# Attention and routed experts on one core: TensorE works on two slots at a time, with a new opening

### What is the reference?

```python
xn = layernorm(layernorm(x)) * gamma + beta
q, (k, v) = xn @ w_q, split(ctx @ w_kv)               # 16 heads of 64
attn = softmax(q * 64**-0.5 @ k.T)
x = x + tanh(g_xattn) * tanh(gate) * ((attn @ v) @ w_out + b_out)
z = layernorm(x)
top_v, top_i = top_k(z @ gate_w.T + gate_b, 2)
h = (z @ w0[e].T + b0[e]) * silu(z @ w1[e].T + b1[e])  # for the experts e of a token
x = x + tanh(g_ffn) * sum(softmax(top_v) * (h @ w2[e].T + b2[e]))
```

### What does the change do?

The slots are taken in twos ("duo", half 0 with s = 0, 1 and half 1 with s = 2, 3). PE runs scores, scores, values, values, transposes, a projection, transposes, a projection; what uses `pj` for the batch before follows the projection directly. The probabilities lie in a ring of 12 slots instead of 8, transposes and values lag further behind the scores. ACT and DVE take their work in a new order. V of pairs 0 and 1, which stood in the opening, is projected in half 1 of pair 0 of the first turn; V of the other pairs is projected in odd pairs, as before. The double layer norm is done in one, by var * (1 + eps) + eps * eps. In the opening the weights are split in a first part, which the first pair needs, and the rest, which GpSimd does; gamma and beta are loaded earlier. The loops over turns 1 and 2 are written out.

```diff
-DRAIN = [(0, 0), (0, 1), (0, 2), (0, 3), (1, 0), (1, 1), (1, 2)]
+RING = 3 * SLOTS
+UNITS = B * PAIRS
+DRAIN = [(0, 0), (0, 1), (1, 0), (1, 1)]
+def turned(u, half):
+    v = u - 2 + half
+    return [v * SLOTS + kc for kc in ((2, 3), (0, 1))[half] if 0 <= v < UNITS]
+def valued(u, half):
+    v = u - 2
+    return [v * SLOTS + kc for kc in ((0, 1), (2, 3))[half] if 0 <= v < UNITS]
+FIRST = {"k": P, "q": P, "v": 2 * P}
-PJ_FIRST = [("xT", 0), ("xT", 1), ("K",), ("Q",), ("V", 0), ("V", 1)]
+PJ_FIRST = [("xT", 0), ("xT", 1), ("K",), ("Q",)]
+def v_pair(k, first):
+    if first and k == 0:
+        return 0
+    return (k + 1) % PAIRS if k % 2 else None
...
 # sync: gamma and beta ahead of the context and the weights
             sp.dma_start(z[:, :, :], x_v[:, 0]).then_inc(ld_x, 16)
+            sp.dma_start(gam[:, :], ln_gamma).then_inc(ld_affine, 16)
+            sp.dma_start(bet[:, :], ln_beta).then_inc(ld_affine, 16)
...
 # gpsimd: the rest of the low parts of the weights
             inv_std(0)
-            inv_std(1)
-            for m, n, c in ((2, "q", 0), (2, "q", 1), (3, "v", 1)):
-                pool.wait_ge(w_hi, m)
-                nc.gpsimd.tensor_tensor(wl[n][:, c, :], ...)
+            for n in "kqv":
+                pool.wait_ge(w_hi[n], 2)
+                width = (INNER - FIRST[n]) // 2
+                for c in range(DC):
+                    for at in (FIRST[n], FIRST[n] + width):
+                        nc.gpsimd.tensor_tensor(wl[n][:, c, at:at + width], ...).then_inc(w_rest[n], 1)
...
 # scalar
+            def duo(i, k, half, main=True, first=False, last_turn=False):
...
+                if main:
+                    exponent(k, s, n)
+                if half == 1 and valued(u, half):
+                    act.wait_ge(d_done, (u - 2) * SLOTS + SLOTS)
...
+                    nc.scalar.copy(oT[:, (k - 2) % PAIRS, :], ops[:, :]).then_inc(o_evac, 1)
+                if turns:
+                    put_probT(turns[0])
+                if main:
+                    exponent(k, s + 1, n + 1)
+                if ahead and half == 0:
+                    hi_k(pj_at(i, k, ("K",)), (k + 1) % 2)
+                if ahead and half == 1 and v_pair(k, first) is not None:
+                    put_v(pj_at(i, k, ("V", 0)), 0, v_pair(k, first) % 4)
...
+                if turns:
+                    put_probT(turns[1])
+                if ahead and half == 0:
+                    hi_q(pj_at(i, k, ("Q",)), (k + 1) % 2)
+                if ahead and half == 1 and v_pair(k, first) is not None:
+                    put_v(pj_at(i, k, ("V", 1)), 1, v_pair(k, first) % 4)
...
 # vector
+                if main:
+                    largest(s, n)
+                if 0 < n <= UNITS * SLOTS:
+                    inverse(n - 1)
+                if main:
+                    largest(s + 1, n + 1)
+                if turns:
+                    put_probT(turns[0])
+                if main:
+                    inverse(n)
+                if ahead and half == 0:
+                    lo_k(u + 1, (k + 1) % 2)
+                if main:
+                    after(i, k, s, first, last_turn)
+                if turns:
+                    put_probT(turns[1])
+                if ahead and half == 0:
+                    lo_q(u + 1, (k + 1) % 2)
+                if main:
+                    after(i, k, s + 1, first, last_turn)
...
 # tensor
+                if main:
...
+                    for s in (2 * half, 2 * half + 1):
+                        scores(k, s, u * SLOTS + s)
+                for g in valued(u, half):
+                    values(g)
+                turns = turned(u, half)
+                for m, s in enumerate((2 * half, 2 * half + 1)):
+                    if turns:
+                        turn_over(turns[m])
+                    if main and not (last_turn and k == PAIRS - 1):
+                        ahead_of(i, k, s, first)
...
+                    if main and not first:
+                        for use in POST.get((k, s), []):
+                            post(i, k, use)
...
-            with pe.Fori(1, B - 1) as i:
+            for i in range(1, B - 1):
                 turn(i)
```

More of the change, by code:

```diff
@@ L108, in pj_uses @@
                 order.append((k, ("Q",)))
-            if s >= 2 and k % 2 and ahead:
+            if s >= 2 and v_pair(k, not post) is not None and ahead:
                 order.append((k, ("V", s - 2)))
@@ L155, in ln_at @@
     if isinstance(i, int) and i == 0:
-        return 2 + which
+        return 1
     if isinstance(i, int) and i >= B - 1:
-        return 4 + 3 * (B - 2) + i - (B - 1)
-    return i * 3 + (1 + which)
+        return 2 * (B - 1) + i - (B - 1)
+    return i * 2 + which
 def wait(eng, sem, value):
@@ L343, in build @@
         z_v = z_dram[0:T, :].rearrange("(b t p) d -> p b t d", b=B, p=P)
-        raw = {n: prob[:, *RAW_AT[n]].rearrange("p a b -> p (a b)").rearrange("p (c n) -> p c n", c=DC) for n in "kqv"}
+        raw = {n: prob[:, at:at + 2].rearrange("p r h s -> p (r h s)").rearrange("p (c n) -> p c n", c=DC)
+               for n, at in (("k", 8), ("q", 10), ("v", 6))}
         def hrows(h):
@@ L523, in turn @@
                         inv_std(ln_at(i, 0))
-                    if g == 5 and not last_turn:
+                    if g == 10 and not first:
                         inv_std(ln_at(i, 1))
-                    if g == 10 and not first:
-                        inv_std(ln_at(i, 2))
                     if 0 <= g - PUT_AT < QC * TOPK and not first:
@@ L539, in _ @@
             turn(0, first=True)
-            with pool.Fori(1, B - 1) as i:
+            for i in range(1, B - 1):
                 turn(i)
@@ L650, in exp_gap, with exponent, put_probT @@
                 nc.scalar.activation(e_gap[:, :], gap[:, :], ACT.Exp).then_inc(e_gap_ok, 1)
-            def slot(i, k, s, main=True, first=False, last_turn=False):
-                g = k * SLOTS + s
-                n = i * TURN_SLOTS + g
-                ahead = main and not (last_turn and k == PAIRS - 1)
[L656 to L661, removed]
+            def exponent(k, s, n):
+                act.wait_ge(max_done, n + 1)
+                for h in range(2):
+                    e = nc.scalar.activation(prob[:, n % RING, h, :], sc[:, s % 2, h, :], ACT.Exp,
+                                             bias=nmax[:, n % 8, h:h + 1], scale=1.0, accum_out=ssum[:, n % 8, h:h + 1])
+                e.then_inc(exp_done, 1)
+            def put_probT(g):
+                act.wait_ge(t_ready[0], g + 1)
+                wait(act, d_done, g - 1)
+                nc.scalar.copy(probT[:, g % 2, 0, :], tps[0][:, :]).then_inc(t_evac[0], 1)
+            def duo(i, k, half, main=True, first=False, last_turn=False):
+                u = i * PAIRS + k
+                s = 2 * half
+                n = u * SLOTS + s
+                turns = turned(u, half)
+                ahead = main and not (last_turn and k == PAIRS - 1)
+                if main:
+                    exponent(k, s, n)
+                if half == 1 and valued(u, half):
+                    act.wait_ge(d_done, (u - 2) * SLOTS + SLOTS)
                     if k == 2 and main and not first:
@@ L672, in slot @@
                     nc.scalar.copy(x_hi[:, :, :], xn[:, :, :]).then_inc(bs_hi, 1)
[L673 to L688, removed]
+                if main and not first:
+                    for use in POST.get((k, s + 1), []):
                         post(i, k, use)
-                    if (k, s) == EXP_AT:
-                        exp_gap(i)
             def turn(i, first=False, last_turn=False):
                 for k in range(PAIRS):
-                    for s in range(SLOTS):
-                        slot(i, k, s, first=first, last_turn=last_turn)
+                    for half in range(2):
+                        duo(i, k, half, first=first, last_turn=last_turn)
             hi_k(2, 0)
+            high_w_first("v")
+            high_w_rest("v")
             hi_q(3, 0, first_ps[3])
-            for half in range(2):
-                put_v(4 + half, half, 0, first_ps[4 + half])
+            act.wait_ge(ld_small, 16 * 6)
+            nc.scalar.activation(tg[:, :], gates[:, :], ACT.Tanh).then_inc(tanh_done, 1)
             turn(0, first=True)
-            with act.Fori(1, B - 1) as i:
+            for i in range(1, B - 1):
                 turn(i)
             turn(B - 1, last_turn=True)
-            for k, s in DRAIN:
-                slot(B, k, s, main=False)
+            for k, half in DRAIN:
+                duo(B, k, half, main=False)
             def silu_of(t):
@@ L1019, in put_tiles, with largest, inverse, put_probT @@
                 dve.wait_ge(tok_ok, 3 * m + 3)
[L1021 to L1043, removed]
+            def largest(s, n):
+                dve.wait_ge(sc_ready, n + 1)
+                nc.vector.tensor_reduce(nmax[:, n % 8, :], sc[:, s % 2, :, :], axis=AX.X, op=ALU.max,
+                                        negate=True).then_inc(max_done, 1)
```

(120 more changed lines are left out.)

118 lines of the change are left out of this document (46 added, 72 removed).

### What did one profiled run look like?

The page is one execution under the profiler, slowest core; times in us unless marked ns, Lnnn a source line. Parts: engine busy times, 40 slices in busy tenths (PEclk is TensorE's granted clock), DMA queues, the critical chain, the costliest instruction groups (busy, mean ns, idle before and its releaser), DMA issues.

```text
span 941.1 us, 14461 instructions
## 1 busy us (share of the span) xinstructions
PE 831.3 (88%) x4494; PEld 567.5 (60%) x4495; DVE 598.2 (64%) x1073; ACT 488.1 (52%) x992; POOL 540.8 (57%) x440
## 2 busy tenths in 40 slices
PE   1799999999999999999999999988777978787873
PEld 1566666676666566665666666466655766665662
DVE  5575665756666665576554667557794576777672
ACT  4365665535456544646653556525554454555451
POOL 5354444425357533437542546635688798888883
PEclk9799999999999999999999999999997899999898
DMA  6200001001003000100000002758222222222222
GB/s 246 46 1 1 1 24 45 1 1 46 1 1 68 2 1 23 45 1 1 2 1 23 23 1 96 223 217 305 61 33 30 37 42 35 33 34 39 39 34 23
DMA packets 24108, 44.36 MB, mean 47 GB/s; under 512 B 4176, under 2 KB 18896, under 8 KB 23024
## 3 DMA queue, kind: packets, MB, share of 16 engines
q1 hardware_dynamic: 15408, 33.05, 10.7%
q0 software_dynamic: 8640, 10.53, 7.3%
HBM read 33.83 MB, written 9.73 MB: 46 GB/s over the span
## 4 chain that ended last, share of the span: by engine, by line
PE 72%; issue 8%; POOL 7%; DMA 5%; DVE 4%; ACT 1%; SPq 1%; POOLq 1%; DVEq 0%; ACTq 0%
PE proj L1171 16%; PE attn_out L1231 12%; PE trans L1277 11%; PE scores L1247 11%; PE scores L1171 7%; PE proj L1208 5%; PE attn_out L1367 4%; DMA xg<-z_dram,idx 2%; POOL out_x L572 2%; DMA out_x<-yw,idx_add 2%; POOL prob L494 1%; POOL table_dram L506 1%; DVE wu_lo L801 1%; DMA gw<-in_gate_wT 1%; POOL idx_add L566 1%
## 5 line engine op out<-in xcount | busy, mean ns | idle before, releaser
L494 POOL TENSOR_TENSOR prob<-prob,rsum 128x1024 f32<-128x1024 f32 x128 | 242.5, 1895 | 298.4 <-DVE rsum L1028 298.1
L684 ACT ACTIVATE prob<-scores,nmax 128x512 f32<-128x512 f32 x256 | 175.3, 696 | 20.3 <-DVE nmax L1031 19.7
L1031 DVE TENSOR_REDUCE nmax<-scores 128x2 f32<-128x1024 f32 x128 | 155.9, 1218 | 20.4 <-PE scores L1247 19.7
L1231 PE MATMUL attn_out<-probT,v_sb 128*64 128x512 f32 x512 | 137.9, 617 | 0.0
L1277 PE MATMUL trans<-ident,prob 128*128 128x128 f32 x1024 | 135.3, 275 | 2.3 <-POOL prob L494 1.3
L1277 PEld LDWEIGHTS trans<-ident,prob 128*128 128x128 f32 x1024 | 116.7, 142 | 25.0 <-issue 8.8
L1171 PE MATMUL scores<-wu_hi,xT_hi 128*128 128x512 f32 x156 | 74.5, 477 | 52.9 <-issue 45.0
L1041 DVE COPY probT<-trans 128x512 f32<-128x512 f32 x128 | 87.5, 684 | 41.4 <-PE trans L1277 41.4
L676 ACT COPY probT<-trans 128x512 f32<-128x512 f32 x128 | 75.4, 589 | 33.2 <-PE trans L1277 33.1
L572 POOL DMA_INDIRECT out_x<-yw,idx_add x39 | 65.7, 1683 | 39.9 <-issue 13.3
L801 DVE TENSOR_TENSOR wu_lo<-we,wu_hi 128x1408 fp32r<-128x1408 f32 (+2 forms) x39 | 86.1, 2208 | 1.0 <-issue 1.0
(11 more groups left out here) (194 smaller groups left out, 1570.4 us busy)
## 6 DMA issues: line engine op xcount, KB each, us to landing
we<-in_w_exp SPq DMA_DIRECT2D x8, 1536.0 KB, 7.5
we<-in_b_exp SPq DMA_DIRECT2D x8, 640.0 KB, 9.2
z<-in_x SPq DMA_DIRECT2D x4, 512.0 KB, 6.3
ctx_raw<-in_ctxT SPq DMA_DIRECT2D x4, 512.0 KB, 5.7
prob<-in_w_kv SPq DMA_DIRECT2D x2, 1024.0 KB, 10.0
x_res<-in_x SPq DMA_DIRECT2D x4, 512.0 KB, 7.9
out_x<-x_res SPq DMA_DIRECT2D x4, 512.0 KB, 3.0
z_dram<-z SPq DMA_DIRECT2D x4, 512.0 KB, 2.9
```

The source lines that it names most:

```text
L494: nc.gpsimd.tensor_tensor(pv, pv, rsum[:, r, :].unsqueeze(2).broadcast_to([P, 2, S]), ALU.mult).then_inc(p_ready, 1)
L684: e = nc.scalar.activation(prob[:, k % 2, h, s, :], sc[:, s % 2, h, :], ACT.Exp, bias=nmax[:, r, h:h + 1], scale=1.0, accum_out=ssum[:, r, ...
L1031: nc.vector.tensor_reduce(nmax[:, r, :], sc[:, s % 2, :, :], axis=AX.X, op=ALU.max, negate=True).then_inc(max_done, 1)
L1231: last = nc.tensor.matmul(ops[hrows(h), :], v_sb[:, ring, kc, hrows(h)], probT[:, at, h, :], start=kc == 0, stop=kc == QC - 1)
```

### How long did it take before?

| | us |
|---|---|
| median of three runs | 943.36 |
| the profiled execution's own time | 942.76 |
| its span in the profile | 941.1 |
| PE busy | 831.3 (88%) |
| DVE busy | 598.2 (64%) |
| POOL busy | 540.8 (57%) |
| ACT busy | 488.1 (52%) |

### What did the forecast say?

TensorE was taken to bound the attention stage, busy 199.51 of 200 us. The terms summed as 943 - 32 + 34 + 12 + 24 - 11 = 970 us, shaded to 956, range 925 to 978.

### Did it help?

Run time went up by 5.4%.

| | before | after |
|---|---|---|
| median of the runs, us | 942.56 | 994.83 (986.41 to 997.0) |
| profiled execution, us | 942.76 | 994.39 |
| its span, us | 941.1 | 992.7 |
| first score matmul, us | 31.95 | 22.00 |
| PE busy, us | 831.3 (88%) | 823.1 (83%) |

The change makes the kernel slower: the ratio is 1.0542 (95% interval 1.0476 to 1.0609), about 52 us.

What follows compares the result with a forecast made beforehand.

Steps and rivals of the forecast that it cites:

- The saving of 32 us by grouping: Attention stage on PE: two slots at a time halve changes of kind of matmul, 0.5 us for each of 64 double slots.
- 0.7 us of waiting in each of 48 double slots with two projections, 34 us: Projection buffer: free at about 7.5 us into the double slot, while PE wants it for Q at 6.8.
- 1 us where no projection stands between the transposes: Double slots with nothing between the two transposes: about 1 us of waiting in each of 12, 12 us.
- The order behind the second exponential as the reason: ACT: evacuation of the projection now stands behind the second exponential (1.46 us), so the buffer is free later than PE wants.
- 24 us for Y, zT and CT directly behind a projection: Work following a projection without transposes or values between: 1.5 to 2 us each, some 8 us per turn in three turns.
- 11 us saved in the opening: Before the first scores: without second norm, wait for small loads and V projections, scores begin at about 20 us, not 31.95.
- The shading by a third: Whole sum: since the waits come from differences of small numbers, they are shaded by a third, taking 970 to 956 us.

### Why was the prediction right in its direction and wrong in its size?

The forecast was slower, 956 us (925 to 978); measured were 994.8.

A double slot is two slots of 128 queries, which the changed kernel does together.

**The main cause is the one that was forecast.** There is one PSUM buffer for all projections. In the kernel before, transposes and values stand between two of its uses, time enough for ACT and DVE to empty it. In the changed order a use comes sooner behind the last one, and PE waits: 48.2 us between 72 and 640 us, where it waited 1.8 us before. Two experiments show it from both sides. In the kernel before, moving the seven uses of the buffer for the batch before (Y, zT and CT) up to the projection, and nothing else, cost 28.4 us (970.5 against 942.1). In the changed kernel, emptying the buffer sooner (ACT's copies ahead of the second exponential, and the buffer free before DVE's low part, which leaves the low parts zero) took 46.8 of the 52 us away, to 948.0; at most 8.5 of the 46.8 can be the clock's.

**What failed is a set of terms that the sum put at nothing.** Its four terms for the attention stage (32 us saved by grouping, 34, 12 and 24 us of new waits) make +38 us. Outside the first five double slots and half 0 of pair 7 (the double slot ahead of which the data for the next batch are made) the stage took 34.8 us more. In the first five double slots it took 11.5 us more, in half 0 of pair 7 12.4, and in the tail 2.9: 26.8 us, all of one sign, for which the sum had no term. They carry its 970 close to the 994.8 that were measured. The steps one by one:

**The saving of 32 us by grouping** was right within a few us. With the buffer free sooner, a plain double slot with K and Q took 8.21 us against 8.76 for two slots before, 0.55 us less where 0.5 was forecast. The profile puts it at the changes of kind of matmul: one slot's scores take 0.90 us, two together 1.60, one slot's values 1.01, two together 1.87, and eight transposes 0.85 us ahead of a projection, where they took 0.96 ahead of values. In a double slot without a projection the saving is smaller, about 0.3 us. The Trainium skill, TensorEngine Tiling (Array Packing), Key Properties, says that a change of tiling mode drains TensorE. The trace agrees, at about 0.1 us where 64-row scores begin and end.

**0.7 us of waiting in each of 48 double slots with two projections, 34 us:** right for K and Q (12.2 us in 19 waits of Q for the low part of K, and the sixteen plain ones ended 0.2 us each above before), wrong for V. V has only ACT's copy and no low part, and ACT's instructions follow each other about 0.1 us sooner than their durations say; the seven double slots with V alone came out 0.3 us each shorter than before (59.49 against 61.70 in all).

**1 us where no projection stands between the transposes:** 0.5 to 0.6 us was measured.

**The order behind the second exponential as the reason** was half right. With the copies put ahead of it, the plain double slots with K and Q stayed (143.86 and 143.02 us for sixteen), since K is ready when that exponential is nearly over; V gained, and so did the first turn, by 2.5 us of idle time in its first five double slots.

**24 us for Y, zT and CT directly behind a projection** was too small. The forecast had 1.5 to 2 us for each and some 8 us per turn, but there are seven such uses in a turn, which at that price make 10.5 to 14. PE waited 31.1 us for them, 1.5 us in each of 21 places. The twelve double slots concerned took 30.0 us more, in two of them partly by a fall of the clock.

**11 us saved in the opening** is the first step that failed, by what stands behind it. Scores did begin 9.95 us sooner (22.00 us, not 31.95), but the next five double slots took 11.53 us more, 47.34 against 35.81, so nothing was saved. PE has no transposes or values yet to put between projections, and the V projections now stand there: it was idle for 5.7 us more, with waits for the buffer of up to 2.7 us. The other 5.8 us it was busy, at a granted clock of 0.79 and not 0.95. With ACT's copies put ahead of the second exponential the clock was 1.00 there, and the same matmuls took 6.0 us less.

**Half 0 of pair 7 was not in the sum:** +12.4 us, 10.6 of them in the first three turns. DVE makes the low parts for the next batch ahead of its second copy of transposes, and both the values and the next maxima wait for it. With ACT's casts moved to the start of the double slot before, this fell by 3.5 us, and one of DVE's low parts took 2.92 us and not 1.22. What holds up the rest is argued from the order of DVE's work and was not tried. In the last turn, which has no such low parts, it was 1.8 us, and DVE's counting of tiles stood ahead of its maxima.

**The clock was not in the sum.** The mean granted clock was 0.954 to 0.966 of full speed in four executions with the change, against 0.965 to 0.977 in the nineteen of the kernel before for which it is recorded. Times the spans, that is on the mean 81 against 55 us at 1.2 GHz, the rest at 2.4. In 26 us more of half speed PE can lose at most 13 us. They are not beside the differences told above but within them, in the first five double slots above all. How much of it the waits caused was not tried.

**The shading by a third** led away from the result. The sum was 970, and it was cut to 956 because its waits are small differences. It is not a third either: the waits were 70 us, a third of them is 23, and 956 takes 14 off. Single waits came out smaller than forecast (V, the transposes) and others larger (Y, zT and CT), and nearly made up for each other. That these two errors met is luck; the 26.8 us that had no term are what the sum lacked.

### What carries over to other kernels?

When work is grouped on the busiest engine, write down for every single buffer the time from its last write to its release, and put the work that now stands between two uses beside it: the spacing in the old order may have been what hid it. A wait of 0.7 us in a double slot takes back all that the grouping saves in it, 0.55 us, and 1.5 us in 21 places more cost 31 us. Follow the fill of a pipeline past its first instruction, since an earlier start is worth nothing where the next stage then waits. And when a sum comes from rows, look for double slots that it has no term for rather than shrink it.

### What did the runs show of the hardware?

Two instructions of DVE and GpSimd that overlap can hold each other up. With ACT's casts moved ahead, GpSimd's multiply, 1.89 us by itself, took 2.80 us behind DVE's c_lo (two SBUF inputs), and x_lo behind it took 2.92 us, where the same instruction took 1.22 us in the changed kernel with GpSimd idle. In the same way k_lo took 0.69 us with one input from PSUM (28 times, most of them under a multiply of GpSimd) and 1.15 us on the mean with its inputs from SBUF alone, where the three that hardly met a multiply took 0.69 us too. The Trainium skill, GPSIMD Engine Reference, Specifications, has GpSimd's SBUF interfaces shared with VectorE, with contention where a DVE instruction has two SBUF inputs; the trace agrees.

TensorE's clock fell more often in the changed kernel: between 72 and 640 us its record has half speed in five stretches, 17 us in all, where that of the kernel before has two, 7 us, the second of them in the experts. In one of the five, at a Y matmul that followed a wait of 2.32 us, sixteen matmuls took 5.41 us and not 3.72.

With both edits the spread of the changed kernel's runs was wide (945.53 to 957.35 us in eight) against 938.94 to 944.37 in eleven of the kernel before. Its cause is open.
